# Weight-piece stores ahead of expert 0's load, key, query and value weights one by one, and a tail of plain stores

### What does this kernel compute?

```python
def xattn(x, context, Wq, Wk, Wv, Wo, bo):          # 32 x 128 tokens of 256, 16 heads of 64
    q, k, v = x @ Wq, context @ Wk, context @ Wv     # context has 192 columns
    attn = softmax(q k^T / sqrt(64))                 # per batch element and head
    return (attn v) @ Wo + bo

def ffn(x, Wg, bg, W1, b1, W2, b2, gamma, beta):     # 8 experts, 1024 hidden, the best 2 of each token
    logits = x @ Wg + bg
    combine = softmax of the top 2 logits, 0 elsewhere
    h = gelu(x @ W1[e] + b1[e])                      # for each expert e
    y = h @ W2[e] + b2[e]
    return layer_norm(x + sum_e combine[e] * y[e], gamma, beta)

x = x + xattn(layer_norm(x), ctx_768, ...)
out = x + ffn(layer_norm(x), ...)
```

### What was edited?

Three places are changed.

In the last group SyncE stores pieces 4 to 7 before it waits for the projections and loads expert 0, where it loaded first.

In the prologue SyncE loads Wk, Wq, Wv, Wo. The ring's order is k6, q6, k7, q7, v6, v7, and each projection waits for its own weights only (`project_keys` and `project_values` are new). The splitting of Wo goes into step 0 of group 0, behind the second exponentials on ScalarE and the second sums on VectorE, and TensorE waits for it before its first output projection. SyncE waits for three splits, not two, before it loads expert weights.

In the tail the groups are normalised in batches of 4 and 4. SyncE reads x2 plus beta back from `out` into `x2_all`, eight transfers of 512 KB behind gamma's; VectorE adds it after the multiplication by gamma; SyncE stores each group by a plain DMA and waits for all eight. GpSimd's accumulating DMAs are gone. (`ADDED` is 0, so all groups go this way.)

```diff
-TAIL = (2, 3, 3)
+TAIL = (4, 4)
+ADDED = 0
...
-PRO = ["c0", "c1", "x0", "x1", "k6", "v6", "q6", "k7", "v7", "q7"]
+PRO = ["c0", "c1", "x0", "x1", "k6", "q6", "k7", "q7", "v6", "v7"]
...
+                for n in range(4, PIECES):
+                    store_piece(g, n)
                 if last:
                     drained(sp, g, ("q5", 0), ("k5", 0), ("v5", 0))
                     for half in piece_stored:
                         sp.wait_ge(half, (NG - 1) * (PIECES // 2) * 32)
                     weights.load(sp, 0)
-                for n in range(4, PIECES):
-                    store_piece(g, n)
                 if not last:
                     load_w2(after)
...
-            for n, src in ((1, Wk), (0, Wv)):
+            def load_context_weights(n, src):
                 sp.dma_start(stage[:, n, 0:INNER], src[0:P, :]).then_inc(w_in[n], 16)
...
+            load_context_weights(1, Wk)
             sp.dma_start(wq_stage.rearrange("p (k n) -> p k n", k=KD), Wq.rearrange("(k p) n -> p k n", p=P)).then_inc(w_in[2], 16)
+            load_context_weights(0, Wv)
...
-            sp.wait_ge(w_ready, 2)
+            sp.wait_ge(w_ready, 3)
             load_w1(0)
...
                     exponentials(g, m, 1)
+                    if is_first(g) and m == 0:
+                        late_weights_hi(1, wo_hi, wo_stage)
...
             tokens_hi(-1)
+            late_weights_hi(0, wq_hi, wq_stage)
+            keys(-1, NM - 2)
             weights_hi(0, wv_hi, wv_end)
-            late_weights_hi(0, wq_hi, wq_stage)
-            keys_and_values(-1, NM - 2)
             queries(-1, NM - 2)
-            keys_and_values(-1, NM - 1)
-            late_weights_hi(1, wo_hi, wo_stage)
+            keys(-1, NM - 1)
             queries(-1, NM - 1)
+            values(-1, NM - 2)
+            values(-1, NM - 1)
...
                     sums_of(g, m, 1, link)
+                    if is_first(g) and m == 0:
+                        late_weights(1, wo_lo, wo_hi, wo_stage)
...
             tokens_lo(-1)
+            late_weights(0, wq_lo, wq_hi, wq_stage)
             weights_lo(1, 0, wv_lo, wv_hi, wv_end)
-            late_weights(0, wq_lo, wq_hi, wq_stage)
-            late_weights(1, wo_lo, wo_hi, wo_stage)
...
+                if is_first(g) and m == 3:
+                    pe.wait_ge(w_ready, 4)
...
             drained(pe, -1, ("c0", 0), ("c1", 0))
+            pe.wait_ge(w_ready, 1)
+            project_keys(-1, NM - 2)
+            drained(pe, -1, ("x0", 0), ("x1", 0))
             pe.wait_ge(w_ready, 2)
-            project_context(-1, NM - 2)
-            drained(pe, -1, ("x0", 0), ("x1", 0))
+            project_tokens(-1, NM - 2)
+            project_keys(-1, NM - 1)
+            project_tokens(-1, NM - 1)
             pe.wait_ge(w_ready, 3)
-            project_tokens(-1, NM - 2)
-            project_context(-1, NM - 1)
-            project_tokens(-1, NM - 1)
+            project_values(-1, NM - 2)
+            project_values(-1, NM - 1)
             pe.wait_ge(small_in, 64)
-            pe.wait_ge(w_ready, 4)
...
+            for g in range(ADDED, NG):
+                sp.dma_start(x2_all[:, g - ADDED, :, :], rows_of(out, g)).then_inc(x2_in, 16)
             sp.wait_ge(added, 16 * SLOTS)
...
+            for g in range(ADDED, NG):
+                sp.wait_ge(finished, g - ADDED + 1)
+                sp.dma_start(rows_of(out, g), sum_all[:, g, :, :]).then_inc(put, 16)
+            sp.wait_ge(put, 16 * (NG - ADDED))
...
-            def add_out(g):
-                pool.dma_start(rows_of(out, g), sum_all[:, g, :, :], accum_op=ALU.add).then_inc(stored, 16)
...
-                nc.vector.tensor_tensor(sum_all[:, g, :, :], sum_all[:, g, :, :],
-                                        gamma_all[:, :].unsqueeze(1).to_broadcast([P, GB, D]), ALU.mult).then_inc(scaled, 1)
+                scale_by_gamma = nc.vector.tensor_tensor(sum_all[:, g, :, :], sum_all[:, g, :, :],
+                                                         gamma_all[:, :].unsqueeze(1).to_broadcast([P, GB, D]), ALU.mult)
+                link(scale_by_gamma)
+                nc.vector.tensor_tensor(sum_all[:, g, :, :], sum_all[:, g, :, :], x2_all[:, g - ADDED, :, :], ALU.add).then_inc(finished, 1)
 
             dve.wait_ge(params_in, 16)
+            dve.wait_ge(x2_in, 16 * (NG - ADDED))
             scale(0)
-            scale(1)
-            for g in range(TAIL[0]):
-                finish(g)
-            scale(2)
-            for g in range(TAIL[0], NG):
+            for i in range(1, len(TAIL)):
+                scale(i)
+                for g in range(sum(TAIL[:i - 1]), sum(TAIL[:i])):
+                    finish(g)
+            for g in range(NG - TAIL[-1], NG):
                 finish(g)
```

More of the change, by code:

```diff
@@ L668, in projected @@
                 queries(g, m)
-                keys_and_values(g, m)
+                keys(g, m)
+                values(g, m)
             def queries(g, m):
@@ L674, in queries, with keys, values @@
                 nc.scalar.activation(qT[:, m % 2, :], ring[:, b, :], ACT.Copy, scale=DH ** -0.5).then_inc(free[b], 1)
-            def keys_and_values(g, m):
+            def keys(g, m):
                 b = filled(act, f"k{m}", g)
                 nc.scalar.activation(kT[:, m % 2, :], ring[:, b, :], ACT.Copy).then_inc(free[b], 1)
+            def values(g, m):
                 b = filled(act, f"v{m}", g)
@@ L1004, in project_context, with project_keys, project_values @@
                 mm(ring[:, bv, :], cT_end_lo[DH:P, t], wv_end[DH:P, half], start=False, stop=True).then_inc(full[bv], 1)
+            def project_keys(g, m):
+                cols = slice(chunk(m) * P, chunk(m) * P + P)
+                bk = take(pe, f"k{m}", g)
+                three(ring[:, bk, :], wk_hi[:, cols], wk_lo[:, cols], cT_hi[:, :], cT_lo[:, :], True, False)
+                mm(ring[:, bk, :], wk_end[:, cols], cT_end_hi[:, :], start=False, stop=False)
+                mm(ring[:, bk, :], wk_end[0:DH, cols], cT_end_lo[0:DH, :], start=False, stop=True).then_inc(full[bk], 1)
+            def project_values(g, m):
+                c = chunk(m)
+                bv = take(pe, f"v{m}", g)
+                t, half = slice(c % GB * P, c % GB * P + P), slice(c // GB * 512, c // GB * 512 + 512)
+                three(ring[:, bv, :], cT_hi[:, t], cT_lo[:, t], wv_hi[:, half], wv_lo[:, half], True, False)
+                mm(ring[:, bv, :], cT_end_hi[:, t], wv_end[:, half], start=False, stop=False)
+                mm(ring[:, bv, :], cT_end_lo[DH:P, t], wv_end[DH:P, half], start=False, stop=True).then_inc(full[bv], 1)
             def scores(g, m):
@@ L1177, in experts @@
         y = sb("y", [P, 2, D])
-        sum_all = sb("sum_all", [P, NG, GB, D])
+        sum_all, x2_all = sb("sum_all", [P, NG, GB, D]), sb("x2_all", [P, NG - ADDED, GB, D])
         gamma_all = sb("gamma_all", [P, D])
@@ L1192, in experts @@
         meta_ready, token_ready, b2w_ready, added = sem("meta_ready"), sem("token_ready"), sem("b2w_ready"), sem("added")
-        params_in = sem("params_in")
+        params_in, x2_in, finished, put = sem("params_in"), sem("x2_in"), sem("finished"), sem("out_stored")
         sum_in = [sem(f"sum{g}_in") for g in range(NG)]
         chain, norm_ready, normed = sem("norm_chain"), sem("norms_ready"), sem("normed")
-        scaled, stored = sem("scaled"), sem("out_added")
         block = ctx.enter_context(nc.Block())
@@ L1264, in _ @@
             step(SLOTS - 1, 0)
-            def add_out(g):
-                pool.dma_start(rows_of(out, g), sum_all[:, g, :, :], accum_op=ALU.add).then_inc(stored, 16)
-            for g in range(NG):
-                pool.wait_ge(scaled, g + 1)
-                add_out(g)
-            pool.wait_ge(stored, 16 * NG)
         @block.scalar
```

### What did one profiled run look like?

One profiled execution on the slowest core, in us unless ns is written; L12 is line 12 of the kernel. 1 busy time (PEld: TensorE's weight loads), 2 busy tenths in 40 slices (PEclk: granted clock), 3 DMA queues, 4 the chain that ended last, 5 costly groups with the idle time before them and its releaser, 6 DMA issues. The chain is left out here.

```text
span 1204.9 us, 27620 instructions
## 1 busy us (share of the span) xinstructions
PE 1053.6 (87%) x8003; PEld 919.9 (76%) x8004; DVE 674.5 (56%) x1596; ACT 586.0 (49%) x1423; POOL 609.4 (51%) x864
## 2 busy tenths in 40 slices
PE   4899999999999999999241999999999999999900
PEld 3688888888888888888141899999889999999800
DVE  4555666766676576657224555555555555555563
ACT  3666676666667666666210443434334343434332
POOL 1456677677877767786142234343333434434311
PEclk9999999999999999999665999999999999999965
DMA  9123253444425344242434526236555263622157
GB/s 298 70 88 141 93 187 125 132 166 127 162 105 189 114 131 166 104 165 93 150 122 123 171 35 189 50 60 179 143 134 158 37 166 83 182 50 44 27 157 130
DMA packets 95863, 152.07 MB, mean 126 GB/s; under 512 B 12752, under 2 KB 63312, under 8 KB 95824
## 3 DMA queue, kind: packets, MB, share of 16 engines
q1 hardware_dynamic: 70864, 119.97, 30.1%
q0 software_dynamic: 14448, 21.96, 10.2%
q10 hardware_dynamic: 10512, 9.65, 3.0%
HBM read 86.33 MB, written 65.22 MB: 126 GB/s over the span
## 5 line engine op out<-in xcount | busy, mean ns | idle before, releaser
L607 POOL TENSOR_TENSOR probs<-probs,row_rec 128x512 f32<-128x512 f32 x128 | 132.3, 1039 | 125.0 <-DVE row_rec L818 124.9
L1288 ACT ACTIVATE hid<-hid 128x512 f32<-128x512 f32 x142 | 89.8, 632 | 172.0 <-DVE hid L1350 172.0
L687 ACT ACTIVATE probs<-s_ps,neg_max 128x128 f32<-128x128 f32 x512 | 147.2, 385 | 43.8 <-DVE neg_max L881 43.8
L1414 PE MATMUL yo_ps<-w_hi,hT_hi 128*128 x568 | 165.1, 291 | 2.8 <-issue 1.7
L881 DVE TENSOR_REDUCE neg_max<-s_ps 128x4 f32<-128x512 f32 x128 | 82.5, 686 | 139.3 <-PE s_ps L1013 139.1
L1416 PE MATMUL yo_ps<-w_hi,hT_lo 128*128 x568 | 159.6, 281 | 0.0
L1415 PE MATMUL yo_ps<-w_lo,hT_hi 128*128 x568 | 159.2, 280 | 0.0
L206 POOL TENSOR_TENSOR cells<-cells 128x1 f32<-128x1 f32 x194 | 37.7, 194 | 223.2 <-DMA sum_dram<-y,token 96.5
L1283 ACT ACTIVATE hT_hi<-ht_ps 128x512 fp32r<-128x512 f32 x142 | 77.2, 595 | 118.6 <-PE ht_ps L1451 118.6
L1237 POOL DMA_INDIRECT sum_dram<-y,token x71 | 113.1, 1593 | 40.1 <-issue 32.6
L1350 DVE TENSOR_TENSOR hid<-h_ps,b_all 128x512 f32<-128x512 f32 x142 | 98.2, 692 | 59.6 <-PE h_ps L1416 42.3
(11 more groups left out here) (184 smaller groups left out, 2627.1 us busy)
## 6 DMA issues: line engine op xcount, KB each, us to landing
stage<-in_L_ffn_W SPq DMA_DIRECT2D x16, 1024.0 KB, 6.4
w_split<-piece_hi SPq DMA_DIRECT2D x64, 256.0 KB, 2.2
w_split<-piece_lo SPq DMA_DIRECT2D x64, 256.0 KB, 2.4
w_hi<-w_split SPq DMA_DIRECT2D x32, 512.0 KB, 3.3
w_lo<-w_split SPq DMA_DIRECT2D x32, 512.0 KB, 3.7
tile<-routed_in ACTq DMA_DIRECT2D x69, 129.0 KB, 2.1
tokens<-in_x SPq DMA_DIRECT2D x8, 512.0 KB, 3.6
x_bo<-in_x SPq DMA_DIRECT2D x8, 512.0 KB, 3.7
```

The source lines that it names most:

```text
L607: pool.tensor_tensor(probs[:, m % 2, a, :, :], probs[:, m % 2, a, :, :], row_rec[:, a, :].unsqueeze(2).to_broadcast([P, GB, P]), ALU.mult) ...
L687: last = nc.scalar.activation(probs[:, m % 2, a, b, :], s_ps[:, a, b, :], ACT.Exp, bias=neg_max[:, a, b:b + 1])
L1288: nc.scalar.activation(hid[:, 512 * a:512 * a + 512], hid[:, 512 * a:512 * a + 512], ACT.Gelu).then_inc(h_ready, 1)
L1414: mm(out, a_hi, b_hi, start=start, stop=False)
```

### How long did it take before?

| | us |
|---|---|
| median of 3 runs | 1206.14 (1205.98 to 1206.78) |
| the profiled execution | 1206.9 |
| its span | 1204.9 |
| TensorE busy | 1053.6 (87%) |
| VectorE busy | 674.5 (56%) |
| ScalarE busy | 586.0 (49%) |
| GpSimd busy | 609.4 (51%) |

### What did the forecast say?

The largest loss one edit could reach was GpSimd's 29.47 us wait for a store behind expert 0's load. Middle 30.2, start 4.1 and tail 2.7 summed to 37.0 us, giving 1169 us, range 1164.5 to 1175.

### Faster or slower?

| | before | after |
|---|---|---|
| median, us | 1206.06 (1205.17 to 1206.78) | 1169.72 (1166.88 to 1171.5) |
| the profiled execution | 1206.9 | 1171.5 |
| its span | 1204.9 | 1169.7 |
| last scatter-add to the end of the span | 56.0 | 49.8 |

The account below looks back on a forecast made before the run.

Parts of the forecast that it names:

- the gain lies between 30.0 and 31.7 if the load keeps its length: Middle: moving stores ahead of expert 0's load gains 30.0 to 31.7 us with the load at 29.85 us; 30.2 taken.
- the two chains are nearly level: Middle: SyncE's own chain allows the first tile load at 623.1, GpSimd's last scatter at 621.4.
- the 5 us that I estimated by it: Middle: SyncE's load at half rate at worst while the scatters last, some 5 us more, giving 1174.
- from step 2 on the groups are alike and carry the shift: Start: the 4.1 us gained by the maximum of step 1 persists through all later steps and groups.
- my lower bound's mechanism: Start: TensorE's wait in step 1, about 2 us, slows nine or ten matmuls by 0.2 us each; gain only 2.0.
- (b): Start: new waits keep the prologue from full clock; 0.7 of 4.1 us left, 1172.5 us; chance 0.11.
- the 25 us that the prediction had set as its sign: Start: the forecast is wrong there if matmuls are still 0.43 us apart after 25 us.
- rival (a): Tail: brings nothing, as a VectorE multiply-and-add pair costs 2.75 us instead of 2.4; 1171.8 us; chance 0.14.
- 4.4 us lie behind the last landing, which I leave as they are: Tail: the 4.4 us from the last store's landing to the span's end were taken as unchanged.
- (c): Middle: SyncE's load grows by 1 us per weight transfer, tile load 8 us later; 1177 us; chance 0.05.
- (d): Middle: weight transfers slow so much that the kernel is slower than before; 1211 at 9 us each; chance 0.02.
- (e): Middle: the stall stays because pieces 6 and 7 wait for another late store; 1199 us; chance 0.02.

### Why was the prediction right and where it was not?

What was to happen in the three places happened: the stall went, the first scores came earlier, and the plain stores landed earlier. The sizes missed in all three, by 1.8 and 1.8 us too much and 3.5 too little, and 1.8 us were lost where none were forecast. That the total is within 1 us of the forecast is luck.

**Middle: over-sized, 30.2 forecast, 28.4 measured.** The stall went as forecast: the wait before piece 6 is gone, and x2 came 31.9 us earlier beyond the start's shift, against "up to 31.7". The step that failed is "the gain lies between 30.0 and 31.7 if the load keeps its length", and with it "the two chains are nearly level". The start of the load was forecast for 576.6 with a start of 4.1 us, or 578.4 with the 2.3 that came; it was 578.42. From the load's end to the tile load I gave 12.5 us and it took 12.1. Only the load missed: 33.7 us in place of 29.85, and 33.1 to 36.3 in the seven profiles that have this order and the chained load. So the tile load waited for SyncE, some 5 us longer than for GpSimd's scatter, and the kernel without the chain shows that this was the bound: 618.83 is where the scatter alone would have put it. A wait for SyncE of more than 2 us there is the sign that the prediction had set for being wrong in the middle. The barrier behind it hid 2.4 of the 5.4 us. In this profile the rows at which the load grew are those beside GpSimd's scatters: the second pair starts late while those of group 6 run, the last pair is long beside those of group 7, and the pairs in between keep their spacing (7.2 and 6.4 us against 7.15 and 6.5 before). In the kernel after run again it is less clean: there the pairs in between are 7.9 and 7.8 us apart. Nor are the scatters alone: ScalarE's queue issues four pads of 129 KB between 605.6 and 610.4, beside the last pair, and piece 7's stores go out directly ahead of the load. That the scatters are the cause is argued from where the load grew and was not tried by a run. The prediction counted those of group 6 only. The Trainium skill, DMA: Bandwidth & Descriptors, section Queues, rings and completion order, has the DMA engines take turns between queues with work; the 5 us that I estimated by it are nearer to what came (3.3 to 6.5) than my own nothing, though 6.5 is more than the 5 that I took for its worst.

**Start: over-sized, 4.1 forecast, 2.3 in this pair of traces.** The maximum of step 1 was forecast for 38.5 and came at 39.11. The keys, at 17.80 and not 16.5, account for these 0.6 us and more, and they differ from run to run. In the kernel with the late read-back the keys happened to come at 15.52, and the first maximum at 29.39, against 31.2 forecast for 16.5. What failed is "from step 2 on the groups are alike and carry the shift" with its 4.1: my lower bound's mechanism, TensorE's wait in step 1, happened in each kernel that splits Wo there. It took 2.12 us, and the shift fell from 3.5 at step 1 to 2.3 at step 3. I had seen it and priced it at the bound, and did not take it. The Trainium skill, TensorE: Matmul & The Clock Gate, section HAM oscillation — how this bites in real kernels, has waits between bursts put the array back to its half rate. Its example has longer waits than this one; after these 2.12 us the granted clock fell to 0.50 all the same, while I had held that the rows show it only for the wait of 3.74. With every wait doing so, as in (b), 1172.5 would have come; 1169.7 came. Rival (b) went further than what came: the prologue itself reached matmuls 0.23 us apart, from about 26.9 on. The last start at 0.43 is 25.28, at the edge of the 25 us that the prediction had set as its sign. Over all profiles the maximum of step 2 came at 49.5 on average in four with the old prologue and at 46.0 in six with the new one, 3.5 us earlier; so 2.3 is the low side of what the new prologue brings.

**Tail: under-sized, 2.7 forecast, 6.2 measured.** Counted from the last scatter-add I had the first half's scales at 17.4 us, the pairs' end at 46.0 and the landing at 48.9; they came at 18.2, 46.7 and 49.3, 0.8 us late at the first of them, where the second batch of statistics waits 1.65 us for the sums. The pair costs 2.41 us as forecast, so rival (a) is out, and the landing gained 2.2 of the 2.7 us. The step that failed is "4.4 us lie behind the last landing, which I leave as they are". They fell to 0.4, and that is the missing 4.0. With GpSimd's stores at the end there were 4.4, 3.5 and 4.5 us, with SyncE's 0.4 to 0.5 in nine profiles, whichever engine waits and whether the store accumulates or not. What GpSimd does in these 4 us no trace here shows.

**Read-back: at nothing, and it was.** Between slots 56 and 60 single scatter-adds are up to 2.8 us late against their neighbours, as forecast for a late step, and the shift is back at 29.0 by slot 60. Uncovered it costs 9.3 us.

**Experts: 1.8 us that I had not in the sum.** This loss is the remaining part of the table. The stretch from the first to the last scatter-add took 473.4 to 476.5 us in the fourteen profiles, in no relation to the edits; before, at 473.4, was the shortest together with one other. In the kernel after it jumps by 1.8 us at slot 32, which waits for an expert's weights.

**Rivals.** (c) asked for 1 us more on each transfer and 8 us at the tile load; it came to half of that, and the barrier hid nearly half again. (d) and (e) did not happen.

### What carries over to other kernels?

When a wait is taken out, the chain that becomes last should be priced with the traffic that it will newly run beside, not at the length that it had in a quiet stretch; where it is a chain of transfers that wait for each other, look first whether they must. Work moved from a prologue into a loop's first step is only hidden if TensorE does not run dry there, as a wait of 2 us here cost about one more in slow matmuls. And when the last transfer moves to another queue, the time behind its landing is part of the change.

### What was unexpected in the hardware?

- In this case stores on GpSimd's queue at the end leave 3.5 to 4.5 us between the last landing and the end of the span; SyncE's leave 0.4 to 0.5.
- At the start matmuls are 0.43 us apart (21.87, 22.30) although the granted clock reads 1.00; later they are 0.23 apart at the same reading. The windows of the kernel after:

```profile
22.00:24.00 2.00, 2.00 (x6) 1.52 (x5) 0.88 (x1) 1.09 (x2) 0.00 (x0) 1.00 1.12 356
...
28.00:30.00 2.00, 2.00 (x9) 1.22 (x8) 0.00 (x0) 0.95 (x2) 0.00 (x0) 1.00 1.00 398
```

- GpSimd's split of a piece took 2.65 us beside VectorE's subtraction of Wo's low part (37.01 in the kernel after) and 0.62 without it (37.50 in the kernel that splits Wo earlier). It ended at 39.66, 0.5 us after the subtraction, which ran from 36.82 to 39.18.
